# Order of the first loads, two weight sums moved from TensorE to VectorE and GpSimd, and three weight products reordered in a two-layer vision tower

## What was changed

The first loads are issued in another order: all of the projection weights and channel 0 first, and the rows that the class token and positions need behind channel 0. Channel 0 is laid out in three parts of two tiles instead of one. VectorE sums the scaled weights over their six chunks and GpSimd does the same for the bias, so that each TensorE product has one weight tile instead of six; the head sums of VectorE move between the statistics of the channels. `keyT` moves from the end of attention 0 to just after the counting products of the first ranking; `uv` and `valO` now stand behind the product that finds the tokens of the places; `uv_raw` takes the place of `uk_raw`, so that the gather of the first rows waits for `uv`. `bias_o` is summed on GpSimd after the second gather (eight multiplies and seven additions) and finished by two short products during the experts' tiles; the first gelu and the second copy of hidden values wait for that sum. One scaling on GpSimd is written as a product of two tensors.

```diff
--- before.py
+++ after.py
@@ -122,6 +122,7 @@
         average = sb("average", [P, P])
+        ones_col = sb("ones_col", [P, 1])
         ones_row = sb("ones_row", [1, P])
@@ -227,12 +228,15 @@
         qr_raw = late.take(H1, DC)
-        uv_raw = late.take(H1 * DK)
+        uv_raw = uk_raw
+        assert late.next <= R3 + 42 * KB
+        late.next = R3 + 42 * KB
+        o_part = late.take(ED)
+        late.next = R3 + 46 * KB
         wo1_raw = late.take(H1, ED)
+        late.next = R3 + 54 * KB
         uvT = late.take(H1, DC + 1)
         b_o = late.take(ED)
-        assert late.next <= R3 + 56 * KB
-        late.next = R3 + 56 * KB
         ukT = late.take(H1, DC + 1)
@@ -247,6 +251,7 @@
         patch = emb.take(2, G, PS * PS)
+        w_sum, b_sum, b_part = (emb.take(ED) for _ in range(3))
         emb1 = Area(R1, R2 - 8 * KB)
@@ -461,7 +466,7 @@
         PREP = ["q", "k", "v", "b1", "woT", "mix", "woe", "uk0", "uk1", "uq", "router", "keyT", "uv", "valO", "bias_o"]
-        EARLY, FIRST, REST = PREP.index("v"), PREP.index("uk0"), PREP.index("uv")
+        EARLY, FIRST, REST = PREP.index("v"), PREP.index("uk0"), PREP.index("keyT")
         MIX = PREP.index("mix")
@@ -494,6 +499,7 @@
         LAID_BY = [(0 if t < G else C) + c for c, t, _ in PATCHES]
+        LAID_0 = G // 2
         LAID = [PATCHES.index((c, t, 2)) for t in (0, G) for c in range(C)] + [len(PATCHES)]
@@ -514,13 +520,13 @@
         LATENTS = [(which, bl) for bl in range(len(BLOCKS)) for which in range(2)]
+        CONSTS = 3
         e_of = [E0, E1]
...
         ZEROS = (NT1 + 7) // 8
-        PREP_AT = {PAIRS + 1: range(FIRST, FIRST + 2), PAIRS + 2: range(FIRST + 2, FIRST + 4),
-                   PAIRS + 3: range(FIRST + 4, REST)}
+        PREP_AT = {PAIRS + 1: range(FIRST, FIRST + 2), PAIRS + 2: range(FIRST + 2, REST)}
 
@@ -532,11 +538,11 @@
         def _(sp):
-            load(sp, "proj", slice(0, 1))
+            load(sp, "proj", slice(0, 2))
+            load(sp, "x_a0", slice(0, 2))
             load(sp, "sparse")
-            load(sp, "added")
-            for c in range(C):
-                load(sp, f"x_a{c}", slice(0, 2))
+            load(sp, "x_a1", slice(0, 2))
+            load(sp, "x_a2")
             load(sp, "x_b")
@@ -612,7 +618,7 @@
                 if i == 0:
-                    sp.wait_ge(prep_mm, 1 + len(PREP))
+                    sp.wait_ge(prep_mm, 1 + PREP.index("uv") + 1)
                 if i >= 2:
@@ -682,7 +688,18 @@
 
+            ch.did(pool.memset(ones_col[:], 1.0))
             pool.memset(ones_row[:], 1.0).then_inc(consts_ready, 1)
+            pool.wait_ge(ln1_columns, 1)
+            arrived(pool, "proj")
+            for f in range(PC):
+                weights = ln1_cols[:, f // 2, 2 + f % 2:3 + f % 2].broadcast_to((P, ED))
+                ch.did(pool.tensor_tensor(out=b_part if f else b_sum, in0=w_proj[:, f, :], in1=weights, op=ALU.mult))
+                ch.wait()
+                if f:
+                    ch.did(pool.tensor_tensor(out=b_sum, in0=b_sum, in1=b_part, op=ALU.add))
+                    ch.wait()
+            pool.sem_inc(consts_ready, 1)
             arrived(pool, "added")
@@ -748,15 +765,29 @@
                                    op=ALU.mult).then_inc(columns_ready, 1)
-                pool.tensor_scalar(token_of[:, :, 1, :], of_tile[:], iota_p[:, 0:1], None, ALU.mult)\
-                    .then_inc(columns_ready, 1)
+                pool.tensor_tensor(out=token_of[:, :, 1, :], in0=of_tile[:],
+                                   in1=iota_p[:].rearrange("p (t o) -> p t o", o=1).broadcast_to((P, NT, NT0)),
+                                   op=ALU.mult).then_inc(columns_ready, 1)
+
+            def sum_bias_of_values():
+
+                pool.wait_ge(prep_out, prep_done(PREP.index("uv")))
+                arrived(pool, "attn1b")
+                for hd in range(H1):
+                    ch.did(pool.tensor_tensor(out=o_part if hd else bias_o[:], in0=wo1_raw[:, hd, :],
+                                              in1=uvT[:, hd, DC:DC + 1].broadcast_to((P, ED)), op=ALU.mult))
+                    ch.wait()
+                    if hd:
+                        ch.did(pool.tensor_tensor(out=bias_o[:], in0=bias_o[:], in1=o_part, op=ALU.add))
+                        ch.wait()
+                pool.sem_inc(consts_ready, 1)
 
...
                     pool.wait_ge(rows_stored, 16 * NT)
-                    pool.wait_ge(prep_mm, 1 + PREP.index("uk1") + 1)
+                    pool.wait_ge(prep_mm, 1 + PREP.index("uv") + 1)
                 pool.wait_ge(rows_mm[0], i)
@@ -804,6 +835,8 @@
                     rows_of_tile(at)
+                if at == 1:
+                    sum_bias_of_values()
                 if at >= 4:
@@ -837,9 +870,10 @@
             load(act, "ln1")
-            load(act, "proj", slice(1, 4))
-            for c in range(C):
-                load(act, f"x_a{c}", slice(2, 4))
+            load(act, "proj", slice(2, 4))
+            load(act, "x_a0", slice(2, 4))
+            load(act, "added")
+            load(act, "x_a1", slice(2, 4))
             act.preload_act_table_set("natural_log_exp_and_others")
@@ -890,8 +924,12 @@
                 if j < C:
-                    act.activation(patch[:, j % 2, :, :].rearrange("p t (i w) -> p t i w", w=PS),
-                                   x_a[:, j].rearrange("p i (t w) -> p t i w", w=PS), ACT.Copy).then_inc(laid, 1)
+                    whole = patch[:, j % 2, :, :].rearrange("p t (i w) -> p t i w", w=PS)
+                    step = G if j else 2
+                    for t in range(0, G, step):
+                        act.activation(whole[:, t:t + step],
+                                       x_a[:, j].rearrange("p i (t w) -> p t i w", w=PS)[:, t:t + step], ACT.Copy)\
+                           .then_inc(laid, 1)
                     return
@@ -933,10 +971,10 @@
             lay(1)
+            patches_laid_out(1)
+            lay(2)
             act.wait_ge(prep_mm, 1)
             evacuated(prep_out, bias_z, bank(7)[:, 0:ED])
-            patches_laid_out(1)
-            lay(2)
             patches_laid_out(2)
@@ -1058,7 +1096,7 @@
             act.activation(logits[:, :, 0:E0], logits[:, :, 0:E0], ACT.Exp).then_inc(gate_ready, 1)
-            for n in range(REST, len(PREP)):
+            for n in range(REST, len(PREP) - 1):
                 prep_out_of_psum(n)
@@ -1076,6 +1114,10 @@
             def xback(i, s, k):
+                if i == 0:
+                    act.wait_ge(consts_ready, CONSTS + 1)
+                if i == 6:
+                    prep_out_of_psum(len(PREP) - 1)
                 act.wait_ge(hidT_mm[0], i + 2)
@@ -1281,7 +1323,7 @@
             def late_stats_of(c):
-                dve.wait_ge(laid, C + c + 1)
+                dve.wait_ge(laid, LAID_0 + C + c)
                 for t in range(G, PATCH_TILES):
@@ -1297,8 +1339,6 @@
 
-            head_sums(0)
-            head_sums(1)
             dve.wait_ge(consts_ready, 1)
@@ -1311,11 +1351,14 @@
                                              ln1_cols[:, c, k:k + 1], None, ALU.mult))
+            ch.wait()
+            dve.tensor_reduce(w_sum, wg_proj.rearrange("p f e -> p e f"), axis=AX.X, op=ALU.add).then_inc(averages_ready, 1)
             dve.wait_ge(ln1_turned, 2)
-            ch.wait()
             dve.scalar_tensor_tensor(out=wg_proj, in0=over(bank(5)[:, 0:ED], PC), scalar=-1.0 / PD, in1=wg_proj,
...
             for c in range(C):
+                if c:
+                    head_sums(c - 1)
                 arrived(dve, f"x_a{c}")
@@ -1677,6 +1720,8 @@
                 dve.wait_ge(hidT_mm[0], i)
+                if i == 1:
+                    dve.wait_ge(consts_ready, CONSTS + 1)
                 for half in range(2):
@@ -1706,6 +1751,7 @@
                     take_y0(at - 2, at % 2, (at - 2) // 2)
+            dve.wait_ge(prep_mm, 1 + len(PREP))
             for v in (lat_u, lat_k[:, B * S:], p1_ring, lat_v):
@@ -1859,6 +1905,7 @@
                     arrived(pe, "attn1b")
+                    pe.wait_ge(c_norm, PAIRS)
                 elif what == "b1":
@@ -1913,8 +1960,9 @@
                 elif what == "bias_o":
-                    last = product(b[:, 0:ED], [(uvT[:, hd, DC:DC + 1].broadcast_to((P, P)), wo1_raw[:, hd, :])
-                                                for hd in range(H1)] + [(ones_row[0:1, :], b_o[0:1, :])])
+                    pe.wait_ge(consts_ready, CONSTS + 1)
+                    last = product(b[:, 0:ED], [(ones_col[:, 0:1].broadcast_to((P, P)), bias_o[:]),
+                                                (ones_row[0:1, :], b_o[0:1, :])])
                 elif what == "mix":
@@ -1929,7 +1977,9 @@
                 if u in LAID:
-                    pe.wait_ge(laid, LAID.index(u) + 1)
+                    pe.wait_ge(laid, LAID.index(u) + (LAID_0 if u else 1))
+                elif u < LAID_0:
+                    pe.wait_ge(laid, u + 1)
                 ring = patch[:, LAID_BY[u] % 2]
@@ -1961,20 +2011,22 @@
```

(25 more changed lines are left out.)

## What the kernel has to compute

```python
# x: (32, 3, 96, 96); P = 16; PD = 768; ED = 256
patches = x.reshape(b, C, h, P, w, P).transpose(0, 2, 4, 3, 5, 1).reshape(b, h * w, P * P * C)
z = _layernorm(patches, ln1_g, ln1_b)
z = jnp.einsum('bnp,pe->bne', z, W_proj) + b_proj
z = _layernorm(z, ln2_g, ln2_b)
z = jnp.concatenate([cls, z], axis=1) + pos_emb          # (32, 37, 256)
...
# layer 0: attention (16 heads), then h + w * expert(h), 8 experts of 256 -> 1024 -> 256
...
# layer 1: latent attention; the output is
#   sum over heads of (attn @ (c_KV @ W_UV + b_UV)) @ W_O + b_O
...
```

## The kernel as it stood

| | |
|---|---|
| median of three runs | 590.0 us (586.56 to 590.13) |
| profiled execution | 584.71 us, its span 583.1 us |
| mean granted TensorE clock | 0.944 |
| busy in the span | PE 519.6 us (89%), DVE 282.2 (48%), ACT 251.0 (43%), POOL 127.4 (22%) |
| chain that ended last | PE 73%, DVE 8%, ACT 6%, DMA 5% |

### Its profile

One profiled execution on the slowest core, in us unless ns is written; L12 is line 12 of the kernel. 1 busy time (PEld: TensorE's weight loads), 2 busy tenths in 40 slices (PEclk: granted clock), 3 DMA queues, 4 the chain that ended last, 5 costly groups with the idle time before them and its releaser, 6 DMA issues.

```text
span 583.1 us, 11590 instructions
## 1 busy us (share of the span) xinstructions
PE 519.6 (89%) x3990; PEld 328.8 (56%) x3990; DVE 282.2 (48%) x644; ACT 251.0 (43%) x687; POOL 127.4 (22%) x196
## 2 busy tenths in 40 slices
PE   3699797899998779999999847999899979989998
PEld 2588344788886544544554524677654723334596
DVE  4638524555742435544545374367345257832411
ACT  1364677444542124345344624667333047751100
POOL 2100202444311152122211253322003202116000
PEclk9899798799997579999999969999989989999999
DMA  8859392623248811111110549300001922212020
GB/s 197 210 127 301 84 356 92 235 48 57 46 94 242 276 43 36 42 55 45 38 46 29 181 121 389 144 1 1 1 1 50 366 82 75 65 47 83 0 73 11
DMA packets 62842, 64.05 MB, mean 110 GB/s; under 512 B 25721, under 2 KB 52703, under 8 KB 62754
## 3 DMA queue, kind: packets, MB, share of 16 engines
q1 hardware_dynamic: 58216, 51.65, 29.4%
q0 software_dynamic: 3728, 9.97, 5.3%
q10 hardware_dynamic: 842, 1.71, 1.4%
HBM read 51.21 MB, written 12.10 MB: 109 GB/s over the span
## 4 chain that ended last, share of the span: by engine, by line
PE 73%; DVE 8%; ACT 6%; DMA 5%; issue 3%; POOL 2%; SPq 1%; ACTq 1%; DVEq 0%; POOLq 0%
PE psum L1836 23%; PE psum L2211 22%; PE psum L1847 12%; PE psum L2054 3%; PE psum L2092 3%; DMA arena<-in_x 2%; PE psum L2069 2%; PE psum L2313 2%; PE psum L2275 2%; POOL sorted_x L776 1%; DMA arena<-sorted_x 1%; PE psum L1946 1%; PE psum L2343 1%; DMA sorted_x<-xn,slot 1%; PE psum L2323 1%
## 5 line engine op out<-in xcount | busy, mean ns | idle before, releaser
L2211 PE MATMUL psum<-arena 128*64 (+3 forms) x620 | 134.7, 477 | 3.5 <-ACT arena L1226 1.4
L1847 PE MATMUL psum<-ident,arena 128*128 128x128 f32 (+2 forms) x543 | 81.8, 287 | 19.1 <-POOL ones_row L685 5.3
L1847 PEld LDWEIGHTS psum<-ident,arena 128*128 128x128 f32 (+2 forms) x543 | 59.7, 145 | 53.2 <-issue 32.2
L2211 PEld LDWEIGHTS psum<-arena 128*64 128x64 f32 (+1 forms) x620 | 51.4, 123 | 66.0 <-issue 51.5
L1836 PE MATMUL psum<-xT,arena 128*128 128x512 f32 (+1 forms) x240 | 85.2, 509 | 0.5 <-DVE arena L1694 0.5
L1836 PE MATMUL psum<-arena 128*128 128x256 f32 (+1 forms) x240 | 62.0, 414 | 8.5 <-DMA arena<-in_L_tok_b_proj 4.8
L2211 PE MATMUL psum<-xn,arena 128*64 128x256 f32 (+2 forms) x276 | 66.0, 436 | 0.0
L1836 PEld LDWEIGHTS psum<-xT,arena 128*128 128x128 f32 x240 | 42.3, 196 | 38.2 <-issue 36.7
L1836 PEld LDWEIGHTS psum<-arena 128*128 128x128 f32 (+1 forms) x240 | 46.2, 199 | 20.5 <-issue 8.8
L2211 PE MATMUL psum<-xT,arena 128*64 128x512 f32 (+2 forms) x144 | 57.4, 539 | 0.0
L1084 ACT ACTIVATE arena<-psum,b1T 128x64 f32<-128x64 f32 x208 | 44.1, 362 | 14.2 <-PE psum L1847 14.2
(11 more groups left out here) (218 smaller groups left out, 821.8 us busy)
## 6 DMA issues: line engine op xcount, KB each, us to landing
arena<-in_L_ffn_w SPq DMA_DIRECT2D x16, 1024.0 KB, 10.9
arena<-in_L_ffn_gate_up_proj SPq DMA_DIRECT2D x16, 512.0 KB, 9.9
arena<-in_L_ffn_down_proj SPq DMA_DIRECT2D x8, 512.0 KB, 9.6
sorted_y<-arena POOLq DMA_DIRECT2D x26, 128.0 KB, 2.4
arena<-in_x SPq DMA_DIRECT2D x12, 192.0 KB, 14.4
contexts<-arena SPq DMA_DIRECT2D x16, 128.0 KB, 1.8
arena<-in_L_ffn_b SPq DMA_DIRECT2D x26, 64.0 KB, 2.6
arena<-sorted_x SPq DMA_DIRECT2D x13, 128.0 KB, 2.1
```

What stands on the lines that cost most here:

```text
L1847: return pe.transpose(dst, src, ident[0:ident_n, 0:ident_n])
L2211: last = pe.matmul(dst[r], left[:, r], right, start=c == 0, stop=c == len(lefts) - 1)
```

## Expected

The prediction took two stretches, embedding and first ranking, each bound by a chain and not by a whole engine; gains of 7.5 and 4 us, together 11.5 to 12 from 590.0, gave 578 us, range 571 to 585.

## Measured

Run time went up by 1.7%.

The changed kernel takes 597.67 us (median of four runs, 593.82 to 599.13) against 590.07 us before: the ratio is 1.017, with a 95% interval of 1.0117 to 1.0222. It is slower. The profiled execution took 598.34 us with a span of 596.7 us, 13.6 us longer than the 583.1 us of before; its mean granted TensorE clock is 0.923 instead of 0.944. The single executions of one kernel lie some 5 to 9 us apart, so a difference between two medians of four runs is good to about 3 us, and the traces are read at fixed points of the program. The profiled execution of the kernel before, with 584.71 us, was 5.4 us quicker than its median, so the 13.6 us between the two traces are more than the 7.6 us between the medians.

A forecast was written before the change was run, and what follows sets the result against it.

The forecast's parts named there:

- the 15 operations: First ranking: output bias sum on GpSimd at about 0.7 us each, 10.5 us, eating 1 us and part of the rest.
- the removal of the product of 5.72 us: Behind the token product: bias product leaves, uv and valO (estimated 5 us) come in, gaining about 1 us.
- The embedding: Start of the kernel: first standardised tile moves from 38.7 to about 31 us, a gain of 7.5 us.
- the centred weights: Embedding: projection weights expected ready near 18 us, with VectorE's remaining work counted from there.
- the 14 forecast: Embedding: channel 0 expected near 14 us, where the chain had waited for patch rows until 18.47 us.
- The move of the `keyT` product out of the end of attention 0: First ranking: keyT and its eviction leave, VectorE needs about 2 us for the same tiles; gain 2.5 us.
- The rewritten scaling on GpSimd: First ranking: the 1.88 us scaling takes the form that took 0.07 us; gain 1.5 us.
- The short product of the output bias in the tile loop: During tile 6: the reduced product costs about 0.7 us on a bound TensorE.
- The sum itself: Whole forecast: 7.5 us from the embedding and 4 us from the ranking stretch, together 11.5 to 12 us.
- three times 3.7 and 3.5 us: Embedding: TensorE's three projections plus turns and sums, claimed to reach the first tile at about 31 us too.
- The forecast's own rival: GpSimd's 11 and 15 operations take twice their price, first experts' tile stalls some 11 us: 597 us; slower by over 1%, 0.04.

## Looking back

### Why the prediction was wrong

The prediction was 578 us, faster by 12; measured were 597.67 us against 590.07, 1.7% slower.

**The main cause: the output bias was summed on GpSimd in the one place where the experts' tiles wait for GpSimd.** The prediction priced the 15 operations at about 0.7 us each, 10.5 us in all, and that price was nearly right: multiplies took 0.61 us, additions 0.72, the last addition 1.59 beside a copy of VectorE, and the sum filled the 12 us from 212.97 to 224.93 us. What failed is the step behind it, that the sum would only eat about 1 us and a part of the other gains, as the first tile's gelu waits for it. The prediction had no term for the gathers. They stand behind the sum in GpSimd's program from the third tile on; the third gather went out 16.15 us after the first instead of 6.08, and TensorE turned its rows at 228.90 us instead of 219.86. With the output bias alone put back on TensorE as 18 matmuls, the kernel took 587.41 us, a ratio to before of 1.000 (0.9961 to 1.0039), against 1.017 (1.0117 to 1.0222) for the changed kernel: about 10 us. With half of the sum left out it took 590.17 us, a ratio of 1.0072 (1.0035 to 1.0109), and the chain of waits no longer went through the sum. Two waits end late together here, and to remove one isn't enough: with the third and fourth gather issued in the middle of the whole sum the kernel still took 596.39 us, since the first gelu needs the memory that the sum reads. And the removal of the product of 5.72 us, forecast at 1 us together with the two products that came in, gave nothing, since the first rows were being fetched at that time: TensorE turned the first tile's rows at 214.15 us with it and at 214.20 without it. Without it TensorE stood idle for most of the time from 211 to 214 us, and its granted clock was 0.50 from 216 to 220 us, against 1.00 before, where the product had run right up to the tiles; where half of the sum was left out, the first tile's 16 products bound the time and took 6.05 us instead of 3.61.

**The price of an idle TensorE was not in the sum at all.** TensorE stood still from 222.1 to 228.90 us, the granted clock fell from 1.00 to 0.50 between 224 and 225 us, and it was 0.75 from 229 to 240 us, against 1.00 before. The ten turns right behind took 2.39 us instead of 1.24 and the products after them 8.70 instead of 7.11. From the first turn of the third tile's rows to the end of these products went 11.09 us instead of 9.40, so 1.7 us came in addition to the lag of 9.04. In "TensorE: Matmul & The Clock Gate", Part 1, the Trainium skill tells of a clock gate that slows an engine which has been idle; the trace agrees with that, with the turns at 2.39 us after the wait. Layer 1's first products took 5.21 us instead of 3.66, too, at a granted clock of 0.58 from 364 to 366 us against 1.00 before; TensorE had been idle ahead of them in both kernels, so why they are slow in the one only is open.

**The embedding: 7.5 us forecast, 1.8 had, and little of it kept.** Two things had no term in the sum. First, the change puts GpSimd's sum beside VectorE's multiplies, and they took 4.48 us instead of the 1.66 of the kernel before; the centred weights were ready at 19.23 us, where 18 was forecast. Second, and this is what the chain of waits shows, only channel 0 had an arrival in the prediction. Channel 0 was early (12.73 us, better than the 14 forecast); but the rows for class token, positions and scale were put on ScalarE's queue ahead of half of channel 1, and channel 1 was there at 25.65 us, while before all three channels were at hand by 22.5. With these rows behind channel 1 it was there by 19.18 us. With this swap, and with GpSimd's first sum made to wait until VectorE had done, the multiplies took 1.67 us, the first standardised tile came at 29.60 us instead of 36.87, and the kernel took 588.94 us, a ratio of 1.0044 (1.0001 to 1.0087). By the ratios this is 7.4 us below the changed kernel, with the slow output bias still in it. Some 1.4 us of the earlier tile are not due to these two edits: in the kernel with half of the sum left out, which was timed in the same series and has the changed kernel's loads, the multiplies began just as early. So the size of the forecast gain was about right for a schedule without these two collisions, and the chip ran one with both. With the swap alone the first tile came at 35.57 us and the kernel took 595.76 us (two runs).

**The smaller terms.** The move of the `keyT` product out of the end of attention 0 was forecast at 2.5 us, and that was right. Between TensorE's last head product, which ended at 189.07 us before and 191.41 after, and the last deviation (193.56 and 193.34) 2.56 us are gone. But the stretch before it had lost as much: the granted clock was 0.88 from 172 to 178 us and 0.50 from 178 to 184, against 1.00 and 0.96 before, and the lead of 0.97 us at 169 became a lag of 2.34 at the end of that product. Why the clock falls some 5 us earlier there is open; no run was made for it, but all six kernels with parts of the change put back or altered show it, with 0.50 to 0.68 from 178 to 184 us. The rewritten scaling on GpSimd was forecast at 1.5 us and gave 0.26 (1.88 to 1.62): the form of the operation wasn't what made it long; what did is open. The row of 0.07 us in the chain, which had been taken for its price, belongs to another operation of the same form, and after the change the chain has that one with 0.41; a row of the chain is only the part of an operation that the chain runs through, and the whole of it took 0.41 us before, too. The short product of the output bias in the tile loop was forecast at 0.7 us and took 1.25.

**The sum itself.** Two of its additions come out otherwise. For the ranking, 2.5 and 1.5 us, with 1 us won and eaten again and 0.7 for the product in the tile loop, make 3.3 us at most and not 4. For the embedding, three times 3.7 and 3.5 us behind weights at 18 put TensorE at 32.6 us and not at 31. Both together take 2.3 us from the forecast gain and leave it inside the stated range, so they are not why it missed.

**The forecast's own rival hit the time for another reason.** It named 597 us, in case GpSimd's operations took twice their price. They took about their price. It also named a stall of some 11 us at the experts' first tile, which is near what came, but put it down to slow operations and not to what stands behind them. That the time fits is luck.

What stays open is the time of both repairs together: the output bias on TensorE and the two collisions of the embedding removed. It wasn't tried.

### What to carry to other kernels

Before work goes to an engine that "has time", read what that engine issues next and who waits for it: an engine that gathers rows for the others has a queue, and 12 us in front of a gather cost 10 us here although the engine was busy for 22% of the span. When two sums are moved at once to VectorE and GpSimd, price each one beside the other, not alone. And a load is only as early as what stands in front of it on its queue, so look at the last piece of the data and not at the first. A product taken out of a time in which TensorE waits anyway gives nothing back; here TensorE even ran the next products at the lower clock without it.

### What the runs showed of the hardware

VectorE's six multiplies of 128x256 float32 by a column took 1.66 and 1.67 us alone and 4.48 us beside GpSimd's products, in five kernels alike (4.47 to 4.49); in a sixth, where they began earlier than in these five, at 7.53 us, it was 3.95. The reduction of 128x1536 took 2.77 us alone and 2.81 to 2.86 beside them. It goes the other way, too: GpSimd's operations on the output bias took 0.61 and 0.72 us, and 1.47 and 1.59 us while VectorE copied expert weights. These are the two copies, in the kernel with the gathers inside the sum:

```profile
218.66 1.47 DVE L1708 COPY xT<-arena 128x2048 f32 x1
220.05 1.63 DVE L1720 COPY xn<-arena 128x2048 f32 x1
```

The Trainium skill says in "SBUF — State Buffer", section "Who interferes with whom", that VectorE and GpSimd share one pair of SBUF ports, that copies and multiplies by a scalar can take it whole while the other waits, and that reductions on this chip never do. The durations above agree for the copies, the multiplies and the reduction; the ports themselves no trace here shows.

The granted clock in the profile's rows isn't TensorE's pace at the start of the program. In the kernel before, 12 matmuls of 128x256 float32 took 5.46 us at 10.65 us and 12 of the same form 2.95 us at 22.72; the clock is recorded at 1.00 for the first and at 0.93 on average for the second, although the second are the quicker ones.
